# Splitting the score maxima into bf16 parts on GpSimd instead of VectorE

### What does this kernel compute?

```python
scores = jnp.einsum('bhtd,bhsd->bhts', q3, k3) * scale + q_on_dir[..., :, None] * k_on_dir[..., None, :]
scores = jnp.where(causal, scores, -jnp.inf)
attn = jax.nn.softmax(scores, axis=-1)
out = jnp.einsum('bhts,bhsd->bhtd', attn, v) ; x = x + out @ wo
logits = xf @ Wr ; topk_p, topk_i = jax.lax.top_k(softmax(logits), 2)
x = x + shared(xf) + sum over the two chosen experts of gate * expert(xf)
```

### What does the change do?

The function `split_maxima` and its three instructions move, unchanged otherwise, from the VectorE program to the GpSimd program. The 32 PT steps leave VectorE's list, and stand in GpSimd's list among its selects. The order of all other steps on every engine stays as it was.

```diff
 VECTOR_ORDER = """
...
-    MX.0.11 MX.0.2 MX.0.13 MX.0.5 MX.0.0 MX.0.8 MX.0.16 MX.0.14 PT.0.0 MX.0.10 QM.0.0 MX.0.18 QK.2.1 PT.0.1
+    MX.0.11 MX.0.2 MX.0.13 MX.0.5 MX.0.0 MX.0.8 MX.0.16 MX.0.14 MX.0.10 QM.0.0 MX.0.18 QK.2.1 MX.0.12 QM.0.1
...
 POOL_ORDER = """
-    N1.1.0 SQ.0.0 N1.2.0 VX.0.0 SK.1.0 SQ.1.0 N1.3.0 MK.0.2 MK.0.3 MK.0.0 MK.0.1 SK.2.0 MK.0.4 MK.0.6 MK.0.7
-    MK.0.5 SQ.2.0 MK.0.10 MK.0.11 MK.0.9 MK.0.8 MK.0.14 N1.4.0 MK.0.15 MK.0.12 MK.0.13 MK.1.3 MK.1.2 MK.1.1
-    VX.1.0 MK.1.0 MK.1.4 N2.0.0 BS.0.0 MK.1.5 MK.1.6 MK.1.7 MK.1.8 MK.1.9 MK.1.10 MK.1.11 SQ.3.0 SK.3.0 MK.1.14
...
+    N1.1.0 SQ.0.0 N1.2.0 VX.0.0 SK.1.0 SQ.1.0 N1.3.0 PT.0.0 MK.0.2 PT.0.1 MK.0.3 MK.0.0 MK.0.1 SK.2.0 PT.0.2
+    MK.0.4 MK.0.6 MK.0.7 MK.0.5 PT.0.3 SQ.2.0 MK.0.10 MK.0.11 MK.0.9 MK.0.8 MK.0.14 N1.4.0 PT.1.0 MK.0.15
+    MK.0.12 MK.0.13 PT.1.2 PT.1.1 MK.1.3 MK.1.2 MK.1.1 VX.1.0 MK.1.0 MK.1.4 N2.0.0 PT.1.3 BS.0.0 MK.1.5 MK.1.6
...
@@ block.gpsimd @@
+            def split_maxima(b, g):
+
+                pool.wait_ge(m_taken, after("MX", b, range(g * NU, g * NU + NU)))
+
+                pool.wait_ge(q_turned, after("TQ", b, range(2)))
+                dst = qrows[:, b % 2, :, R * g:R * g + R, :]
+                link(pool.tensor_tensor(negmax[:, g, 1], negmax[:, g, 0], high_half(negmax[:, g, 0]), ALU.subtract))
+                pool.tensor_copy(dst[:, :, :, 0:2].rearrange("p i r k -> p k i r"), high_half(negmax[:, g]))
+                pool.tensor_tensor(dst[:, :, :, 2], negmax[:, g, 1], high_half(negmax[:, g, 1]), ALU.subtract).then_inc(m_parts, 1)
...
@@ block.vector @@
-            def split_maxima(b, g):
-
-                dve.wait_ge(m_taken, after("MX", b, range(g * NU, g * NU + NU)))
-
-                dve.wait_ge(q_turned, after("TQ", b, range(2)))
-                dst = qrows[:, b % 2, :, R * g:R * g + R, :]
-                link(dve.tensor_tensor(negmax[:, g, 1], negmax[:, g, 0], high_half(negmax[:, g, 0]), ALU.subtract))
-                dve.tensor_copy(dst[:, :, :, 0:2].rearrange("p i r k -> p k i r"), high_half(negmax[:, g]))
-                dve.tensor_tensor(dst[:, :, :, 2], negmax[:, g, 1], high_half(negmax[:, g, 1]), ALU.subtract).then_inc(m_parts, 1)
```

More of the change, by code:

```diff
@@ L169 @@
     S1.1.0 QK.0.1 QK.0.0 BE.0.0 SK.0.0 S1.2.0 QK.1.0 QK.1.1 S1.3.0 MX.0.6 MX.0.9 MX.0.1 MX.0.4 MX.0.3 MX.0.7
-    MX.0.11 MX.0.2 MX.0.13 MX.0.5 MX.0.0 MX.0.8 MX.0.16 MX.0.14 PT.0.0 MX.0.10 QM.0.0 MX.0.18 QK.2.1 PT.0.1
-    MX.0.12 QM.0.1 QK.2.0 MX.1.5 MX.0.15 MX.0.17 MX.0.23 PT.0.2 MX.0.19 MX.1.11 S1.4.0 QM.0.2 MX.1.0 DV.0.0
-    MX.0.22 MX.1.4 MX.1.3 MX.0.21 MX.0.20 PT.0.3 MX.1.1 MX.1.2 QM.0.3 DV.0.1 MX.1.12 MX.1.17 MX.1.23 MX.1.14
-    MX.1.18 MX.1.13 PT.1.0 MX.1.16 QM.1.0 DV.0.2 MX.1.6 MX.1.9 MX.1.15 MX.1.8 PT.1.2 MX.1.10 MX.1.7 PT.1.1
@@ new lines @@
+    QK.2.0 MX.1.5 MX.0.15 MX.0.17 MX.0.23 MX.0.19 MX.1.11 S1.4.0 QM.0.2 MX.1.0 DV.0.0 MX.0.22 MX.1.4 MX.1.3
+    MX.0.21 MX.0.20 MX.1.1 MX.1.2 QM.0.3 DV.0.1 MX.1.12 MX.1.17 MX.1.23 MX.1.14 MX.1.18 MX.1.13 MX.1.16 QM.1.0
+    DV.0.2 MX.1.6 MX.1.9 MX.1.15 MX.1.8 MX.1.10 MX.1.7 QM.1.1 DV.0.3 MX.1.20 MX.1.22 QM.1.2 RS.0.0 S2.0.0 MX.2.4
+    MX.1.19 MX.1.21 MX.2.1 DV.1.0 QK.3.0 MX.2.11 MX.2.0 QK.3.1 S1.5.0 MX.2.5 LG.0.0 MX.2.2 MX.2.3 QM.1.3 MX.2.17
+    RT.0.0 MX.2.6 RC.0.0 MX.2.8 SA.0.0 MX.2.7 DV.1.2 QM.2.0 DV.1.1 MX.2.9 DV.1.3 MX.2.13 MX.2.10 RS.1.0 QM.2.1
@@ new lines @@
+    S2.1.0 MX.3.5 MX.3.11 MX.2.16 MX.2.12 MX.2.23 MX.2.14 MX.2.18 MX.2.22 LG.1.0 QK.4.0 MX.2.20 MX.2.19 RT.1.0
+    QK.4.1 MX.2.21 MX.3.2 RC.1.0 MX.2.15 SA.1.0 MX.3.0 QM.2.2 QM.2.3 MX.3.1 MX.3.3 DV.2.0 S1.6.0 MX.3.12 MX.3.4
+    MX.3.14 DV.2.1 MX.3.17 MX.3.13 MX.3.16 MX.3.23 MX.3.15 MX.3.19 MX.3.10 MX.3.7 MX.3.6 QM.3.0 MX.3.8 MX.3.18
+    MX.3.9 DV.2.3 DV.2.2 MX.3.20 MX.3.22 RS.2.0 S2.2.0 QM.3.1 MX.4.0 MX.3.21 QK.5.0 MX.4.4 MX.4.2 QM.3.2 LG.2.0
+    MX.4.1 MX.4.3 MX.4.6 RT.2.0 MX.4.7 DV.3.0 MX.4.5 RC.2.0 SA.2.0 MX.4.10 QM.3.3 S1.7.0 MX.4.8 MX.4.9 MX.4.12
@@ new lines @@
+    MX.4.11 QM.4.0 DV.3.1 QK.5.1 MX.4.17 MX.4.13 MX.4.14 MX.4.15 MX.4.16 MX.4.22 MX.4.18 MX.4.19 DV.3.2 DV.3.3
+    QM.4.1 QM.4.2 MX.4.23 RS.3.0 S2.3.0 MX.4.20 MX.5.5 DV.4.0 MX.5.11 MX.5.1 MX.5.0 MX.4.21 LG.3.0 MX.5.2 QM.4.3
+    RT.3.0 MX.5.10 RC.3.0 MX.5.4 MX.5.7 QK.6.1 SA.3.0 MX.5.3 MX.5.12 DV.4.1 MX.5.13 QM.5.0 MX.5.9 MX.5.8 MX.5.17
+    MX.5.6 QK.6.0 QM.5.1 DV.4.2 DV.4.3 MX.5.15 MX.5.18 MX.5.16 RS.4.0 S2.4.0 MX.5.14 QK.7.1 MX.5.23 MX.5.22
+    MX.5.19 MX.5.20 QM.5.2 QK.7.0 LG.4.0 MX.5.21 RT.4.0 MX.6.7 RC.4.0 MX.6.1 TB.0.0 QM.5.3 MX.6.23 MX.6.4 MX.6.0
@@ new lines @@
+    SA.4.0 DV.5.0 MX.6.3 MX.6.2 DV.5.1 MX.6.17 MX.6.5 MX.6.11 MX.6.10 QM.6.0 MX.6.9 MX.6.8 MX.6.6 MX.6.12 DV.5.2
+    DV.5.3 XV.0.0 MX.7.5 XV.0.1 RS.5.0 S2.5.0 MX.7.11 MX.6.14 QM.6.1 YE.0.0 DV.6.0 XV.0.2 YE.0.1 LG.5.0 XV.0.3
+    RT.5.0 MX.6.19 MX.6.16 SL.0.0 YE.0.2 XV.0.4 MX.6.18 MX.6.20 MX.6.13 XV.0.5 MX.6.21 RC.5.0 YE.0.3 MX.6.22
+    MX.6.15 MX.7.4 XV.0.6 YE.0.5 QM.6.2 YE.0.4 QM.6.3 XV.0.7 MX.7.18 YE.0.6 XV.0.8 SA.5.0 XV.0.9 MX.7.19 YE.0.7
+    SL.1.0 YE.0.8 MX.7.22 XV.0.10 MX.7.23 MX.7.0 DV.6.1 MX.7.20 XV.0.11 YE.0.9 YE.0.10 XV.0.12 MX.7.2 XV.0.13
@@ new lines @@
+    MX.7.1 MX.7.3 YE.0.11 QM.7.0 MX.7.7 MX.7.21 XV.0.14 YE.0.12 DV.6.3 DV.6.2 YE.0.13 XV.0.15 MX.7.10 XV.0.16
+    MX.7.6 MX.7.8 YE.0.14 RS.6.0 S2.6.0 MX.7.17 XV.0.17 YE.0.15 MX.7.9 MX.7.13 MX.7.16 YE.0.16 QM.7.1 LG.6.0
+    XV.0.18 RT.6.0 MX.7.14 RC.6.0 YE.0.17 XV.0.19 YE.0.18 XV.0.20 TB.1.0 XV.0.21 YE.0.19 YE.0.20 MX.7.15 QM.7.3
+    XV.0.23 XV.0.22 YE.0.21 XV.1.0 MX.7.12 YE.0.23 YE.0.22 DV.7.1 XV.1.1 QM.7.2 DV.7.0 XV.1.2 YE.1.0 CB.0.1
+    XV.1.3 XV.1.4 CB.0.0 YE.1.1 DV.7.2 DV.7.3 YE.1.2 RS.7.0 S2.7.0 SL.2.0 CB.1.0 XV.1.5 CB.1.1 XV.1.6 SL.3.0
@@ new lines @@
+    YE.1.3 LG.7.0 RT.7.0 YE.1.4 XV.1.7 TB.2.0 RC.7.0 YE.1.5 SL.7.0 DG.7.0 XV.1.9 YE.1.6 CB.2.0 XV.1.8 CB.2.1
+    YE.1.7 SL.4.0 YE.1.8 XV.1.10 SA.6.0 SB.2.2 XV.1.11 YE.1.9 CB.3.0 SB.2.0 XV.2.0 SL.5.0 CB.3.1 YE.1.10 YE.1.11
+    SB.2.1 YE.2.0 XV.2.1 CB.4.0 SB.2.3 SA.7.0 XV.2.2 SB.2.4 YE.2.1 CB.4.1 XV.2.3 SB.2.5 SL.6.0 YE.2.2 SB.2.6
+    SB.2.7 XV.2.4 YE.2.3 SB.2.8 XV.2.5 CB.5.1 SB.2.9 CB.5.0 YE.2.4 SB.2.10 XV.2.6 YE.2.5 SB.2.11 SB.2.12 XV.2.7
+    SB.2.13 CB.6.1 YE.2.6 SB.2.14 YE.2.7 CB.6.0 CB.7.1 CB.7.0
@@ L203 @@
 """
 POOL_ORDER = """
-    N1.1.0 SQ.0.0 N1.2.0 VX.0.0 SK.1.0 SQ.1.0 N1.3.0 MK.0.2 MK.0.3 MK.0.0 MK.0.1 SK.2.0 MK.0.4 MK.0.6 MK.0.7
-    MK.0.5 SQ.2.0 MK.0.10 MK.0.11 MK.0.9 MK.0.8 MK.0.14 N1.4.0 MK.0.15 MK.0.12 MK.0.13 MK.1.3 MK.1.2 MK.1.1
-    VX.1.0 MK.1.0 MK.1.4 N2.0.0 BS.0.0 MK.1.5 MK.1.6 MK.1.7 MK.1.8 MK.1.9 MK.1.10 MK.1.11 SQ.3.0 SK.3.0 MK.1.14
-    MK.1.12 MK.1.15 MK.1.13 SC.0.2 VX.2.0 N2.1.0 MK.2.2 MK.2.1 MK.2.0 MK.2.3 SC.0.1 N1.5.0 BS.1.0 MK.2.6 SK.4.0
-    MK.2.4 MK.2.7 MK.2.5 SC.1.2 SC.1.3 SC.0.0 MK.2.10 MK.2.14 MK.2.12 SQ.4.0 MK.2.8 MK.2.15 MK.2.13 MK.2.9
@@ L211 @@
[L211 to L220, removed]
@@ L221 @@
-    GA.3.0 GA.3.3 GA.3.2 GA.4.1 GA.4.0 GA.4.2 GA.4.3 GA.5.2 GA.5.3 GA.5.1 GA.5.0 GA.6.2 GA.6.0 GA.6.3 GA.6.1
+    N1.1.0 SQ.0.0 N1.2.0 VX.0.0 SK.1.0 SQ.1.0 N1.3.0 PT.0.0 MK.0.2 PT.0.1 MK.0.3 MK.0.0 MK.0.1 SK.2.0 PT.0.2
+    MK.0.4 MK.0.6 MK.0.7 MK.0.5 PT.0.3 SQ.2.0 MK.0.10 MK.0.11 MK.0.9 MK.0.8 MK.0.14 N1.4.0 PT.1.0 MK.0.15
+    MK.0.12 MK.0.13 PT.1.2 PT.1.1 MK.1.3 MK.1.2 MK.1.1 VX.1.0 MK.1.0 MK.1.4 N2.0.0 PT.1.3 BS.0.0 MK.1.5 MK.1.6
+    MK.1.7 MK.1.8 MK.1.9 MK.1.10 MK.1.11 SQ.3.0 SK.3.0 PT.2.0 MK.1.14 MK.1.12 MK.1.15 MK.1.13 SC.0.2 VX.2.0
@@ new lines @@
+    PT.2.1 N2.1.0 MK.2.2 MK.2.1 MK.2.0 MK.2.3 SC.0.1 N1.5.0 BS.1.0 MK.2.6 SK.4.0 PT.2.3 MK.2.4 MK.2.7 MK.2.5
+    PT.2.2 SC.1.2 SC.1.3 SC.0.0 MK.2.10 MK.2.14 MK.2.12 SQ.4.0 PT.3.0 MK.2.8 MK.2.15 MK.2.13 MK.2.9 MK.2.11
+    SC.0.3 MK.3.0 PT.3.1 VX.3.0 N2.2.0 PT.3.2 MK.3.1 MK.3.2 SC.1.1 MK.3.3 N1.6.0 SC.1.0 PT.3.3 BS.2.0 MK.3.4
+    MK.3.5 PT.4.0 MK.3.7 MK.3.6 MK.3.8 MK.3.9 SC.2.3 MK.3.11 MK.3.10 PT.4.1 SK.5.0 MK.3.13 MK.3.14 MK.3.15
+    MK.3.12 MK.4.0 SC.2.0 SQ.5.0 PT.4.2 MK.4.2 MK.4.1 MK.4.3 VX.4.0 N2.3.0 SC.2.1 MK.4.10 PT.4.3 MK.4.6 MK.4.5
@@ new lines @@
+    MK.4.4 MK.4.7 BS.3.0 SC.2.2 SC.3.3 MK.4.15 MK.4.14 MK.4.8 MK.4.12 MK.4.13 SC.3.1 PT.5.0 MK.4.9 MK.4.11
+    N1.7.0 SC.3.0 PT.5.1 SK.6.0 SQ.6.0 VX.5.0 N2.4.0 PT.5.2 MK.5.3 MK.5.1 MK.5.0 SC.3.2 MK.5.5 MK.5.2 MK.5.4
+    MK.5.6 SK.7.0 MK.5.7 BS.4.0 SC.4.2 PT.5.3 SC.4.1 SQ.7.0 MK.5.8 MK.5.14 SC.4.0 MK.5.10 MK.5.9 MK.5.11 SC.4.3
+    PT.6.0 MK.5.12 MK.5.13 MK.5.15 MK.6.3 MK.6.1 PT.6.1 VX.6.0 MK.6.0 MK.6.2 N2.5.0 BS.5.0 MK.6.7 PT.6.2 MK.6.6
+    MK.6.5 PT.6.3 MK.6.4 MK.6.13 MK.6.14 MK.6.12 SC.5.2 MK.6.15 MK.6.8 MK.6.9 MK.6.11 SC.5.3 MK.6.10 SC.5.0
@@ L222 @@
+    PT.7.0 SC.5.1 PT.7.3 MK.7.2 N2.6.0 PT.7.1 MK.7.0 VX.7.0 MK.7.1 MK.7.3 SC.6.1 BS.6.0 SC.6.2 SC.6.0 MK.7.5
+    MK.7.4 MK.7.7 SC.6.3 MK.7.6 MK.7.12 PT.7.2 MK.7.15 MK.7.13 GA.0.1 GA.0.2 MK.7.14 GA.0.3 GA.0.0 MK.7.10
+    MK.7.11 MK.7.8 MK.7.9 GA.1.3 GA.1.0 GA.1.1 GA.1.2 N2.7.0 GA.2.0 GA.2.2 GA.2.3 GA.2.1 BS.7.0 SC.7.2 SC.7.3
+    SC.7.1 SC.7.0 GA.3.1 GA.3.0 GA.3.3 GA.3.2 GA.4.1 GA.4.0 GA.4.2 GA.4.3 GA.5.2 GA.5.3 GA.5.1 GA.5.0 GA.6.2
+    GA.6.0 GA.6.3 GA.6.1
 """
@@ L880, in _ @@
```

(4 more changed lines are left out.)

### Where does the old version spend its time?

The page is one execution under the profiler, slowest core; times in us unless marked ns, Lnnn a source line. Parts: engine busy times, 40 slices in busy tenths (PEclk is TensorE's granted clock), DMA queues, the critical chain, the costliest instruction groups (busy, mean ns, idle before and its releaser), DMA issues.

```text
span 597.1 us, 15942 instructions
## 1 busy us (share of the span) xinstructions
PE 550.8 (92%) x5318; PEld 420.3 (70%) x5318; DVE 433.7 (73%) x1147; ACT 389.9 (65%) x687; POOL 333.9 (56%) x434
## 2 busy tenths in 40 slices
PE   3788999999999999999899999999999999899987
PEld 2555556676565656666568887968877769789987
DVE  6699887899989987799984762534744435747888
ACT  5346677676746678847568768857695974554432
POOL 7844746659648777698856010350434377575353
PEclk9799999999999999999999999999999999999999
DMA  6232855000240640711055787877769767898893
GB/s 179 52 101 89 258 182 182 10 19 25 67 132 10 194 98 13 161 22 47 31 181 189 227 267 236 274 236 238 225 199 288 238 188 261 260 318 269 274 318 107
DMA packets 62430, 99.49 MB, mean 167 GB/s; under 512 B 9020, under 2 KB 47840, under 8 KB 61920
## 3 DMA queue, kind: packets, MB, share of 16 engines
q1 hardware_dynamic: 58512, 90.62, 49.4%
q0 software_dynamic: 3840, 7.87, 4.1%
HBM read 83.37 MB, written 31.80 MB: 193 GB/s over the span
## 4 chain that ended last, share of the span: by engine, by line
PE 58%; DVE 13%; issue 7%; DMA 7%; ACT 6%; SPq 5%; POOL 3%; DVEq 0%; POOLq 0%; ACTq 0%
PE banks L1433 10%; PE banks L1520 8%; PE banks L1392 7%; PE banks L1512 7%; PE banks L1343 7%; DVE negmax L1072 5%; DMA xblk<-xs 4%; PE banks L1490 4%; PE banks L1495 3%; ACT probs L930 3%; PE banks L1394 3%; PE banks L1414 2%; PE banks L1362 2%; PE banks L1406 1%; SPq L626 1%
## 5 line engine op out<-in xcount | busy, mean ns | idle before, releaser
L1072 DVE TENSOR_REDUCE negmax<-banks 128x2 f32<-128x768 f32 (+3 forms) x192 | 193.1, 1038 | 36.0 <-PE banks L1394 35.5
L930 ACT ACTIVATE probs<-banks 128x1024 f32<-128x1024 f32 x160 | 154.7, 1025 | 27.7 <-PE banks L1414 20.5
L796 POOL TENSOR_SCALAR_AFFINE_SELECT probs<-probs 128x512 f32<-128x512 f32 x128 | 82.0, 641 | 144.5 <-ACT probs L930 138.5
L968 ACT ACTIVATE hblk<-banks,wcur 128x128 f32<-128x128 f32 x340 | 95.1, 382 | 64.6 <-PE banks L1512 61.2
L1392 PE MATMUL banks<-kpad,qst 128*128 128x256 bf16 (+3 forms) x512 | 114.5, 300 | 6.2 <-DVE negmax L1072 2.7
L1394 PE MATMUL banks<-future,identb 128*128 128x128 bf16 x512 | 95.2, 219 | 0.0
L1512 PE MATMUL banks<-xblkT,wcur 128*128 128x128 f32 x680 | 90.0, 278 | 5.2 <-issue 2.4
L1520 PE MATMUL banks<-wcur,hblk 128*128 128x128 f32 x680 | 90.1, 278 | 0.7 <-ACT hblk L968 0.7
L1512 PEld LDWEIGHTS banks<-xblkT,wcur 128*128 128x128 f32 x680 | 81.9, 192 | 11.2 <-issue 5.6
L1520 PEld LDWEIGHTS banks<-wcur,hblk 128*128 128x128 f32 x680 | 82.1, 192 | 4.4 <-issue 3.5
L822 POOL DMA_INDIRECT xs<-x2n,row x64 | 64.1, 1002 | 36.6 <-issue 28.7
(11 more groups left out here) (156 smaller groups left out, 824.3 us busy)
## 6 DMA issues: line engine op xcount, KB each, us to landing
wcur<-wtab SPq DMA_DIRECT2D x85, 578.0 KB, 5.3
xs<-in_L_attn_x SPq DMA_DIRECT2D x8, 1188.0 KB, 8.2
xblk<-xs SPq DMA_DIRECT2D x85, 64.0 KB
ys<-yblk SPq DMA_DIRECT2D x34, 128.0 KB, 4.6
kpad<-kst SPq DMA_DIRECT2D x64, 64.0 KB, 2.1
xs<-in_L_attn_x SPq DMA_DIRECT2D x8, 505.0 KB, 4.6
acc<-in_L_attn_x SPq DMA_DIRECT2D x8, 256.0 KB, 5.5
wtab<-in_L_ffn_Wproj SPq DMA_DIRECT2D x4, 512.0 KB
```

Of the source, the lines that this page charges most:

```text
L796: pool.affine_select(out=v, in_=v, compare_op=ALU.is_ge, fill=0.0, base=0, pattern=[[0, R], [1, P]], channel_multiplier=-1).then_inc(maske ...
L930: nc.scalar.activation(probs[:, g % 2, heads[0]:heads[-1] + 1, at:at + P * sum(EUNITS[unit])], src, ACT.Exp).then_inc(exp_done, 1)
L968: ins = nc.scalar.activation(hblk[:, k % 3, q, :], one(PLACE["HB", g, s])[:, P * q:P * q + P], ACT.Gelu_apprx_tanh, bias=wcur[:, k % NW, 2 ...
L1072: dve.tensor_reduce(negmax[:, g, 0, tiles - 1, heads[0]:heads[-1] + 1], unit_view(PLACE["M", b, n], tiles), AX.X, ALU.max, negate=True).th ...
```

### How fast was the old version?

| | |
|---|---|
| time, median of 3 runs | 597.27 us (596.37 to 597.45) |
| the profiled execution, its own time | 598.93 us |
| its span in the trace | 597.1 us |
| busy over the span: PE, DVE, ACT, POOL | 550.8, 433.7, 389.9, 333.9 us |
| busy in 30 to 130 us: PE, DVE, POOL | 93.02, 89.72, 53.44 us |
| busy in 130 to 230 us: PE, DVE, POOL | 95.36, 88.96, 72.68 us |
| busy in 230 to 330 us: PE, DVE, POOL | 95.46, 80.53, 73.68 us |
| chain that ended last, by engine | PE 58%, DVE 13%, issue 7%, DMA 7%, ACT 6%, POOL 3% |
| of it the maxima's reductions (L1072) | 5% of the span |
| PE idle until the split's last instruction (L1083) ended | 0.8 us, once |
| POOL idle before its selects (L796), until ACT's exp (L930) | 138.5 us |

### Did it help?

New time over old: 1.0297, so slower.

The changed kernel takes 614.59 us (median of 4 runs, 613.98 to 615.18) against 596.95 us before (4 runs of the same comparison): a ratio of 1.0297, with a 95% interval of 1.0276 to 1.0318. It is slower by 17.6 us. Its profiled execution spans 613.0 us.

The account below looks back on a forecast made before the run. TensorE, busy 93 to 96% and mostly waiting for VectorE, was taken to set the time: 597.3 - 4 (gross gain) + 2 (longer way) = 595.3 us, with 8 chances in 10 for 590.5 to 600.5 us.

Parts of the forecast that it names:

- the longer way from the maxima to the second scores: From maxima to second scores, with splits on GpSimd: gives back 0.2 to 0.5 us at some places, about 2 us.
- TensorE mostly waits for VectorE, which is busy 81 to 90% from 30 to 470 us.: From about 30 to 470 us: TensorE is busy 93 to 96%; VectorE holds 13% of the chain of waits.
- VectorE gives up some 18 us, of which 4 us lie on the chain.: 32 splits leave VectorE, 0.5 to 0.6 us each; most lies beside TensorE's work, gross gain 4 us.
- A split takes 0.8 to 1.0 us on GpSimd.: Each of the 32 splits on GpSimd: estimated 0.8 to 1.0 us with its link, from smallest arithmetic of 240 ns.
- GpSimd has the time, since it idles 138.5 us before its selects.: GpSimd, waiting for the exponentials before its selects, idles 138.5 us and so has time for the 32 splits.
- The way to the other side: Splits behind GpSimd's selects hold back most of 32 transposes 0.3 us beyond the gain; late selects, 603 us; slower: 0.28.

### Why was the prediction wrong?

The main cause of the 17.6 us is the place of eight of the 32 splits in GpSimd's in-order list. Each stands there right behind a long or a waiting step (a norm of 3.1 us and its preparation, 3.3 us of key copies, two row sends of 1 us each, a select that waits for its exponential). TensorE, in order too, needs the split's result next, and stood still in those eight places for 16.8 us, where it had stood 1.2 us with the splits on VectorE. Seven of the eight gaps grew by 0.97 to 4.49 us; that behind the select grew by 0.25 us only. With these eight put back on VectorE, and 24 left on GpSimd, the kernel took 599.60 us against 597.82 us before; with only these eight on GpSimd it took 612.33 us; with all 32 on GpSimd, but the eight moved one to three steps up its list, 599.21 us. So nearly all of the loss comes from the place in the list, and not from the engine or from the price of the instructions.

The step that failed is the price of the longer way from the maxima to the second scores: 2 us were put in for it, and the gaps alone came to 15.6 us more than before.

Point by point:

- *TensorE mostly waits for VectorE, which is busy 81 to 90% from 30 to 470 us.* Of TensorE's 17.8 us of gaps there, 9.7 ended with an instruction of VectorE. But the share holds up to 330 us only; from 330 to 440 us it was 54%, and from 440 to 470 us 42%.
- *VectorE gives up some 18 us, of which 4 us lie on the chain.* The 18 us are right (VectorE's busy time fell by 17.8 us). The 4 us were not measured by themselves and stay open. With all splits on GpSimd and the eight moved up, TensorE is 1.6 us ahead by 60 us, and its gaps from 30 to 470 us that end with VectorE fall from 9.7 to 5.8 us; but those that end with ScalarE or with no visible wait grow by as much and more (from 6.0 to 11.2 us). That kernel is 4.6 us faster than the one whose GpSimd did unused copies and whose VectorE kept its splits, but eight of the steps also stand elsewhere in it.
- *A split takes 0.8 to 1.0 us on GpSimd.* It takes 0.70 to 0.78 us. In sum it is even less than on VectorE (22.7 against 25.3 us), so this step did no harm.
- *GpSimd has the time, since it idles 138.5 us before its selects.* This step failed in kind. A sum of idle time says nothing about when the engine is free. At 186 to 190.6 us it was deep in a norm, when TensorE ran out of other work; 2.59 us of idle time just ahead of the norm went unused, since the norm stood first in the list. Unused copies of the splits, with the same waits, added to GpSimd without taking anything off VectorE, cost 6 us (603.81 against 597.82 us).
- *The longer way costs 0.2 to 0.5 us at some places, about 2 us in all.* This is the term that failed most. TensorE's gaps were 1.0 to 4.5 us long at eight places, 15.6 us more than before in sum. I counted a wait behind one select of 641 ns and named "a longer step" without putting a length on it, although a norm with its preparation took 4.6 us and the key copies 3.3 us, and the list of the change shows which of them a split follows.
- *The way to the other side* (in-order places on GpSimd hold back the transposes, 603 us) had the right direction and the wrong form: not 0.3 us at most of the 32 groups, but long waits at a quarter of them. The late selects that it also named are real, as a side cost: with the eight moved up, TensorE idles 5.5 us before the matmuls with the values, where it had idled 1.1 us.
- *Not foreseen:* the clock. Around the three longest of the gaps TensorE's granted clock went to 0.50 to 0.53 for 3.4, 6.9 and 3.6 us, and its busy time rose by 3.2 us.

The sum from the traces: 15.6 us more of gaps at the eight splits (16.8 less 1.2), 3.2 us more busy time at the lower clock, 2.9 us more idle time before the matmuls with the values (4.0 us, against 1.1 before) make 21.7 us; the spans differ by 15.9 us. The other 5.8 us were given back at other waits: 3.6 us before the matmuls of the second scores, which idled 3.5 us where they had idled 7.1, and the rest in small pieces. How much of it is VectorE's relief, and how much would have come from any delay, was not separated.

### What carries over to other kernels?

Before a step moves to another in-order engine, look at the step that it will stand behind there, how long that one takes and what it waits for, and at how soon the consumer needs the result: in this kernel the loss was about that length less the slack, place by place, and the engine's idle sum of 138.5 us said nothing about it. Of 32 moved steps, the 8 that stood behind a long or a waiting step made nearly all the loss, and moving them up one to three places in the list took it away. And a step that takes no visible time can still push the engine's own later work: here a split of 0.7 us between two selects went with a gap of 1.01 us before the matmuls that needed the selects.

### What did the runs show of the hardware?

- Small operations cost little more on GpSimd than on VectorE. On 128x16 elements the two subtractions have medians of 216 and 263 ns there and 176 and 223 ns on VectorE, 1.2 times as much; the strided bf16 copy of 128x32 takes 324 against 241 ns. The Trainium skill's "GPSIMD Engine Reference", under Engine selection, gives about twice VectorE's time for elementwise operations with two inputs. At this size the measurement decides: 1.2 times.
- The spread goes the other way. On VectorE the slowest of these instructions took 1331, 717 and 783 ns, on GpSimd 273, 331 and 277 ns. The trace of before shows what lay beside them. Of the 96 instructions of the splits on VectorE, the 29 with no GpSimd instruction beside them took at most 242 ns. All 16 that took over 400 ns ended within about 0.1 us of the end of a GpSimd instruction that ran beside them, as here; 44 of the 67 that had one beside them still took under 300 ns. No run was made to test it.

```profile
197.20 1.33 DVE L1081 TENSOR_TENSOR negmax<-negmax 128x16 f32<-128x16 f32 x1
197.21 1.28 POOL L808 TENSOR_TENSOR acc<-acc,b2s 128x512 f32<-128x512 f32 x1
```

- A single gap of 4.49 us cost TensorE more than its length: from 189.60 to 196.50 us its clock was at half, though it had resumed at 191.45 us. Its matmuls were 5.5 us late ahead of the gap, 10.0 us right behind it and 11.2 us at 195.6 us.
- The clock did not fall at every gap of some 2 us. It fell at gaps of 2.37 us (the changed kernel), 1.92 and 2.29 us (the eight splits back on VectorE), and stayed at full at gaps of 2.07 us (the changed kernel, at 234.7 us) and 2.04 us (the kernel before, at 515.1 us).
